# A decoder block of eight batches: the loop turned so that one batch's feed-forward stands beside the next batch's self-attention

## The chip, the cores and the metric

One core of a Trainium2 chip runs the whole kernel. The metric is the device time of one execution in microseconds, the median of three runs for the kernel before.

## The reference, cut to what matters

Eight batches of 512 tokens of width 256 go through self-attention (16 query heads of 16, 4 key heads), causal cross-attention (16 heads of 64) and a feed-forward part with a shared expert and 64 routed ones, each followed by a layer norm.

```python
def reference(x, ctx, ...):                      # x, ctx: (8, 512, 256) f32
    # self-attention
    q, k, v = x @ Wq + bq, x @ Wk + bk, x @ Wv + bv       # 16 heads of 16; 4 key heads
    attn = softmax(einsum('bghnd,bhsd->bghns', q, k) / 4.0)
    x = layernorm(x + (attn @ v) @ Wo + bo)
    # cross-attention, causal, 16 heads of 64
    scores = where(causal, einsum('bqhe,bkhe->bhqk', x @ W_Q + b_Q, ctx @ W_K + b_K) / 8.0, -inf)
    x = layernorm(x + (softmax(scores) @ (ctx @ W_V + b_V)) @ W_O + b_O)
    # feed-forward
    gu = x @ shared_gate_up_w
    shared = (silu(gu[:, :512]) * gu[:, 512:]) @ shared_down_w * sigmoid(x @ shared_gate_w)
    w, idx = top_k(softmax(x @ gate_w), 8)        # capacity 128 tokens an expert, 64 experts
    x = layernorm(x + shared + routed(x, w / sum(w), idx))
```

## The kernel before

Each engine runs a loop of eight turns, one a batch. A turn goes through self-attention, its projection and norm, the cross-attention in 32 steps, its projection and norm, the first products of the next batch ("head"), and the shared feed-forward part with the gate. After the loop come the routed experts and the last norm. Self-attention makes its scores twice: M for the row maxima (VectorE reduces them), X transposed for the exponentials (ScalarE). They go in 32 pairs of heads, M twelve pairs ahead of X, with the products PV1, SM and RS in between. Timelines, lists of events that every engine walks in order, set where each piece stands. The score banks S are used in turn by M, X, the cross-attention's steps and "up"; most other products take turns in the two banks of G.

Of the kernel before, what the change touches and what calls it, by code (L numbers as in the profile page):

```python
# [5 lines left out]
F32 = mybir.dt.float32  # L6
F32R = mybir.dt.float32r
# [17 lines left out]
FS = 512  # L25
FI = 128
# [12 lines left out]
def self_attention_timeline():  # L39

    pairs = [(g, i) for g in range(KV1) for i in range(2 * NT)]
    order, later = [], []
    for m in range(AHEAD):
        order.append(("M", pairs[m]))  # L50
        if m % 3 == 1:
            order.append(("V2", m // 3))
        if m == 2 * NT:
            order.append(("NT", 0))
    for x, (g, i) in enumerate(pairs):
        if x + AHEAD < len(pairs):
            order.append(("M", pairs[x + AHEAD]))
            if pairs[x + AHEAD][1] == 2 * NT - 1:
                later.append((x + 2, ("NT", pairs[x + AHEAD][0])))
# [9 lines left out]
    assert {event for _, event in later} == {("PV1", (KV1 - 1, NT - 1)), ("E1", KV1 - 1), ("SM", KV1 - 1), ("RS", KV1 - 1)}  # L69
    order += [("PV1", (KV1 - 1, NT - 1)), ("E1", KV1 - 1), ("V2", 4), ("SM", KV1 - 1), ("RS", KV1 - 1), ("V2", 5)]  # L70
    return order

CROSS = {"tensor": ("SKT", "SQT", "STV", "ST"),
         "scalar": ("TSK", "TSQ", "TSV", "TS"),  # L80
         "vector": ("SRTKp", "SRTQ", "SRTp", "SRT")}

BESIDE_STEPS = {STEPS: [("xT", 1), ("xT", 0)], STEPS + 1: [("cT", 1), ("cT", 0)]}


def cross_attention_timeline(engine):

    order = [("Q2", 0)]
    for n in range(STEPS + 3):
        u = n // NT
        order += BESIDE_STEPS.get(n, [])
        for letter in CROSS[engine][n % NT]:
# [13 lines left out]
            if letter == "p" and n < STEPS:  # L112
                order.append(("pick", EARLY + n // 2))
    return [event for event in order if event[0] != "pick" or event[1] < CAP // 8]


def head_timeline():

    return ([("xT", c) for c in range(DC)] + [("q1", c) for c in range(DC)] + [("k1", 0), ("v1", 0)] +
            [("cT", c) for c in range(DC)])  # L120


def batch_timeline(engine):

    t = self_attention_timeline()
    fill = [("V2", 6), ("V2", 7), ("K2", 0), ("K2", 1)]
    ln1 = [("ln1", 0), ("norm1", 0)]
    t += [("o1", i) for i in range(2)] + (ln1 + fill if engine == "vector" else fill + ln1)  # L130
    t += [("x1T", c) for c in range(DC)] + cross_attention_timeline(engine)
    t += [("o2", i) for i in range(2)] + [("ln2", 0)]
    head = [("q1", 0), ("q1", 1), ("k1", 0), ("v1", 0)]
    assert sorted(head + sum(BESIDE_STEPS.values(), [])) == sorted(head_timeline())
    if engine == "vector":
        head.insert(1, ("norm2", 0))
    else:
        head.append(("norm2", 0))
    t += head + [("x2T", c) for c in range(DC)]
    t += [("gate", 0), ("up", 0), ("up", 1), ("keys", 0), ("pick", 0), ("up", 2), ("pick", 1), ("up", 3), ("pick", 2)]  # L140
    t += [("down", 0), ("pick", 3), ("down", 1)]
    return t

USES = {"xT": ["xT"], "q1": ["q1"], "k1": ["k1"], "v1": ["v1"], "cT": ["cT"], "V2": ["V2"], "NT": ["nt"],
        "SM": ["sm"], "RS": ["rs"],
        "o1": ["o1"], "x1T": ["x1T"], "Q2": ["q2"], "K2": ["k2"], "PV2": ["PV2"], "o2": ["o2"], "x2T": ["x2T"],
        "gate": ["gate"], "keys": ["keys"], "down": ["down"]}


def build(nc, x, ctx, Wq1, bq1, Wk1, bk1, Wv1, bv1, Wo1, bo1, WQ, WK, WV, WO, bQ, bK, bV, bO,
          gate_w, sgate_w, sup_w, sdown_w, eup_w, edown_w, out):
    order = batch_timeline("tensor")
    head = head_timeline()

    g_first = {}
    for kind, n in head:
        for use in USES[kind]:
            g_first[use, n] = len(g_first)  # L160
    G0 = len(g_first)
    g_index = {}
    for kind, n in order:
        for use in USES.get(kind, []):
            g_index[use, n] = len(g_index)
    NG = len(g_index)
    assert NG % 2 == 0 and G0 % 2 == 0 and all((g_first[use] - g_index[use]) % 2 == 0 for use in g_first)
    s_index = {}
    for kind, n in order:
        if kind in ("M", "X", "S2", "up"):  # L170
            s_index[kind, n] = len(s_index)
    NS = len(s_index)

    HI_PARTS = ("q1", "k1", "K2", "Q2")
    hi_first = {event: i for i, event in enumerate([event for event in head if event[0] in HI_PARTS])}
    hi_index = {event: i for i, event in enumerate([event for event in batch_timeline("scalar") if event[0] in HI_PARTS])}
    assert NS % 2 == 0

    with ExitStack() as stack:
# [6 lines left out]
        def sem(name):  # L186
# [27 lines left out]
        sdownw = sb("sdownw", [P, FS // P, D])  # L214
# [14 lines left out]
        xs = sb("xs", [P, NT, D])  # L229
        cs = sb("cs", [P, NT, D])  # L230
        xT = sb("xT", [P, DC, SEQ])
        cT = sb("cT", [P, DC, SEQ])
        x1s = sb("x1s", [P, NT, D])
        x2s = sb("x2s", [P, NT, ROW])
        parts = sb("parts", [P, 2, 2, SEQ], F32R)
        q1st = sb("q1st", [P, 4, SEQ], F32R)
# [5 lines left out]
        q_slots = [q1st[:, :, :], parts[:, :, :, :].rearrange("p a b n -> p (a b) n"),  # L242
                   k2s[:, :, :, :].rearrange("p a b n -> p (a b) n")]
        KQ = 4 * HD1 + 1
# [3 lines left out]
        k1parts = v2s[0:KV1 * HD1, 0, :].rearrange("p (s n) -> p s n", s=2).bitcast(F32R)  # L248
        negmax1 = sb("negmax1", [P, 2, 4, NT])
# [3 lines left out]
        rwide = probs[:, 0, 0, :]  # L253
# [15 lines left out]
        gprob = probs[:, 0, 1, 0:NT * E].rearrange("p (t e) -> p t e", t=NT)  # L269
        grest = probs[:, 1, 0, 0:NT * E].rearrange("p (t e) -> p t e", t=NT)  # L270
        keyv = probs[:, 1, 1, 0:NT * E].rearrange("p (t h e) -> p t h e", t=2, h=2)
# [7 lines left out]
        hid = pT[:, 0, 0, :, :]  # L279
        tnh = pT[:, 0, 1, 0:2, :]  # L280
        y0s = pT[:, 0, 1, 2:4, :].rearrange("p a (b n) -> p (a b) n", b=2)
# [27 lines left out]
        zero_row = zero[0:1, :].rearrange("p (o n) -> p o n", o=1).to_broadcast([1, 4, SEQ])  # L309
# [8 lines left out]
        passed = sem("passed")  # L318
        x_in = sem("x_in")
# [15 lines left out]
        q1_in = [sem(f"q1_in{i}") for i in range(3)]  # L335
        nm_in = [sem(f"nm_in{i}") for i in range(3)]
# [58 lines left out]
        FIRST = None  # L395

        def g_uses(b, use, n):

            return g_first[use, n] + 1 if b is FIRST else G0 + b * NG + g_index[use, n] + 1

        def g_done_count(b, k):

            return 1 + k // 2 + 1 if b is FIRST else 1 + (G0 // 2) + b * (NG // 2) + k // 2 + 1

        def g_written(eng, b, use, n):

            eng.wait_ge(g_ready, g_uses(b, use, n))

        def head_no(b):

            return 0 if b is FIRST else b + 1

        def g_landed(eng, b, use, n):

            g = (g_first if b is FIRST else g_index)[use, n]
            eng.wait_ge(g_done[g % 2], g_done_count(b, g))

        def g_bank(use, n):
            return G[:, g_index[use, n] % 2, :]

        def g_sem(use, n):
            return g_done[g_index[use, n] % 2]


        def s_written(eng, b, kind, n, bank=1):

            eng.wait_ge(s_ready, 2 * (b * NS + s_index[kind, n]) + bank + 1)

        def s_landed(eng, b, *steps):


            need = {}
            for step in steps:
                k = s_index[step]
                need[k % 2] = max(need.get(k % 2, 0), k // 2 + 1)
            for k, count in sorted(need.items()):
                eng.wait_ge(s_done[k][1], 1 + b * (NS // 2) + count)

        def s_slot(kind, n):
            return S[:, s_index[kind, n] % 2, :, :]  # L440

        def s_sem(kind, n, bank):
            return s_done[s_index[kind, n] % 2][bank]
# [9 lines left out]
        CONSTS = 14  # L453
# [6 lines left out]
        def turn(eng, copy, b, n):  # L460
# [3 lines left out]
            eng.wait_ge(t_ready, step_no(b, n) + 1)  # L464
            if u >= 2:

                g_written(eng, b, "PV2", u - 2)
# [6 lines left out]
        def _(sp):  # L474
            def load_x(batch):
                sp.dma_start(xs[:], x[batch].rearrange("o (t p) d -> p (o t) d", p=P)).then_inc(x_in, 16)
# [972 lines left out]
```

## Time and profile before

| | |
|---|---|
| median of 3 runs (lowest to highest) | 2442.97 us (2441.04 to 2445.51) |
| the profiled execution: time, span | 2443.2 us, 2441.5 us |
| TensorE (PE) busy | 2051.8 us, 84% |
| VectorE (DVE) busy | 1408.9 us, 58% |
| ScalarE (ACT) busy | 965.8 us, 40% |
| mean granted TensorE clock | 0.945 |
| chain that ended last | PE 56%, DVE 15%, issue 12%, DMA 7%, ACT 7% |
| 720 to 730 us (cross-attention): PE, DVE, ACT busy | 9.82, 9.16, 5.20 us |
| 840 to 850 us (feed-forward ends, next self-attention begins) | 7.39, 7.19, 0.59 us |
| 880 to 890 us (self-attention) | 9.90, 8.15, 5.47 us |

Busy times are those in which an engine's instructions run. A matmul's record can overlap the one before it, so a group's busy time is less than its count times its mean where several run side by side. A float32 product of TensorE is recorded as two matmuls. Idle time of an engine matters only where the others wait for it.

### The profile page before, as it was taken

The numbers are of one execution on the slowest core, as the hardware profiler recorded it, in microseconds if no ns is written. First come the engines' busy times: TensorE is split into PE (matmuls) and PEld (weight loads), VectorE is DVE, ScalarE is ACT, GpSimd is POOL, SyncE is SP. The second block draws the span as 40 slices with busy tenths as digits, with TensorE's granted clock in tenths as the row PEclk, the third lists the DMA queues.
The fourth block names the chain that finished last, engine by engine and source line by source line (L and its number), as shares of the span: only waits on it lengthen the run. The fifth ranks groups of instructions, "written<-read, shape, count | busy, mean of one in ns | idle before, by whom it ended". The sixth has DMA issues, their size and how long they took to land.

```text
span 2441.5 us, 34233 instructions
## 1 busy us (share of the span) xinstructions
PE 2051.8 (84%) x10431; PEld 1211.2 (50%) x10431; DVE 1408.9 (58%) x3309; ACT 965.8 (40%) x2336; POOL 276.6 (11%) x259
## 2 busy tenths in 40 slices
PE   5988898988988898989998898889898899856561
PEld 2455545554555445554555454554555445535450
DVE  4467474847475555847384647656584738553334
ACT  1646144532554163523453155515362345402223
POOL 3000000000000000000000000000000000007885
PEclk8999999999999999999999899989999999979986
DMA  8200400013000400040000300040003100058987
GB/s 217 71 1 1 85 19 1 1 37 66 3 1 1 94 10 1 1 85 19 1 1 25 71 10 1 1 94 10 1 1 69 35 1 1 9 120 221 215 206 234
DMA packets 81236, 124.83 MB, mean 51 GB/s; under 512 B 11548, under 2 KB 54812, under 8 KB 80392
## 3 DMA queue, kind: packets, MB, share of 16 engines
q1 hardware_dynamic: 65208, 89.43, 15.2%
q0 software_dynamic: 15824, 32.94, 6.0%
q8 instruction: 96, 1.57, 0.3%
q14 instruction: 108, 0.88, 0.1%
HBM read 83.34 MB, written 38.44 MB: 50 GB/s over the span
## 4 chain that ended last, share of the span: by engine, by line
PE 56%; DVE 15%; issue 12%; DMA 7%; ACT 7%; POOL 1%; SPq 1%; DVEq 1%; ACTq 0%; POOLq 0%
PE G L761 25%; DMA sum<-xT,idx_add 6%; PE T L841 5%; PE T L910 5%; PE S L761 5%; PE S L831 4%; PE S L818 4%; DVE negmax L1244 3%; DVE negmax L1147 3%; ACT probs L1022 3%; PE S L900 2%; ACT parts L1062 2%; PE G L918 2%; PE G L855 1%; DVE pT L468 1%
## 5 line engine op out<-in xcount | busy, mean ns | idle before, releaser
L1244 DVE TENSOR_REDUCE negmax<-S 128x1 f32<-128x512 f32 x512 | 322.8, 684 | 114.1 <-PE S L818 87.5
L1082 ACT ACTIVATE pT<-S 128x512 f32<-128x512 f32 x512 | 276.5, 598 | 180.7 <-PE S L831 178.9
L1022 ACT ACTIVATE probs<-S,negmax 128x128 f32<-128x128 f32 (+3 forms) x512 | 265.0, 527 | 173.6 <-DVE negmax L1147 172.7
L910 PE MATMUL T<-ident,probs 128*128 128x128 f32 x1280 | 190.8, 280 | 78.2 <-DVE probs L1156 37.9
L910 PEld LDWEIGHTS T<-ident,probs 128*128 128x128 f32 x1280 | 139.2, 141 | 194.2 <-DVE probs L1156 148.8
L1147 DVE TENSOR_REDUCE negmax<-S 128x2 f32<-128x256 f32 (+3 forms) x256 | 209.0, 816 | 30.0 <-PE S L900 30.0
L668 POOL TENSOR_SCALAR varps<-mv 128x4 f32<-128x4 f32 x16 | 3.7, 230 | 1734.7 <-DVE mv L1169 1734.7
L900 PE MATMUL S<-k2s,parts 64*128 64x128 f32 (+3 forms) x1536 | 188.2, 350 | 0.0
L761 PE MATMUL G<-xT,wq 128*128 128x512 f32 x328 | 176.3, 668 | 10.6 <-ACT xT L1010 10.6
L1156 DVE TENSOR_SCALAR probs<-probs,rrow 128x128 f32<-128x128 f32 (+3 forms) x512 | 174.9, 384 | 9.1
L761 PE MATMUL G<-wo,zT 128*128 128x256 f32 x768 | 169.0, 380 | 7.0 <-ACT zT L1012 7.0
L468 ACT COPY pT<-T 128x512 f32<-128x512 f32 (+1 forms) x128 | 102.4, 800 | 161.4 <-PE T L910 160.5
L761 PEld LDWEIGHTS G<-wo,zT 128*128 128x128 f32 x768 | 145.3, 190 | 31.6 <-issue 12.6
L918 PE MATMUL G<-pT,v2s 128*64 128x512 f32 (+3 forms) x1024 | 152.0, 439 | 8.8 <-ACT pT L468 8.8
L1010 ACT COPY v2s<-G 128x512 f32<-128x512 f32 x48 | 28.2, 587 | 308.9 <-PE G L761 308.9
L818 PE MATMUL S<-k1st,q1st 128*128 128x512 f32 x256 | 113.2, 517 | 33.5 <-DVE negmax L1244 17.8
L841 PE MATMUL T<-pT,v1s 128*32 128x512 f32 x1024 | 136.4, 604 | 0.4
L761 PE MATMUL G<-wv,cT 128*128 128x512 f32 x256 | 131.7, 645 | 0.0
L900 PEld LDWEIGHTS S<-k2s,parts 64*128 64x128 f32 x1536 | 114.7, 186 | 29.1
L761 PE MATMUL S<-xT,supw 128*128 128x512 f32 x256 | 125.9, 649 | 0.1
L761 PE MATMUL G<-cT,wk 128*128 128x512 f32 x256 | 124.0, 612 | 0.0
L1142 DVE SCALAR_TENSOR_TENSOR parts<-G,bqc,parts 128x512 fp32r<-128x512 f32 x64 | 48.1, 751 | 125.6 <-ACT parts L1062 125.6
(174 smaller groups left out, 3012.4 us busy)
## 6 DMA issues: line engine op xcount, KB each, us to landing
zT<-fn_expert_gate_up_w_dram SPq DMA_DIRECT2D x64, 256.0 KB, 3.4
q_parts<-parts SPq DMA_DIRECT2D x36, 256.0 KB, 2.2
q1st<-q_parts SPq DMA_DIRECT2D x68, 128.0 KB
pT<-L_ffn_expert_down_w_dram SPq DMA_DIRECT2D x64, 128.0 KB, 3.8
token_table<-x2s POOLq DMA_DIRECT2D x8, 640.0 KB, 8.2
xs<-in_x_dram SPq DMA_DIRECT2D x9, 512.0 KB, 6.7
cs<-in_ctx_dram SPq DMA_DIRECT2D x9, 512.0 KB, 9.2
k1st<-k_parts SPq DMA_DIRECT2D x36, 128.0 KB, 3.6
```

What stands on the lines that cost most here:

```text
L468: copy(pT[:, u % 2, :, 0:nk, qt * P:(qt + 1) * P], T[:, :, 0:nk * P].rearrange("p j (k n) -> p j k n", k=nk)).then_inc(pt_ready, 1)
L761: last = nc.tensor.matmul(dst, a, m, start=(i == 0), stop=(i == n - 1))
L818: nc.tensor.matmul(scores(b, "M", n, j), q_slots[g % 3][:, 2 * (i % 2) + j, (i // 2) * P:(i // 2 + 1) * P], k1st[:, g, :], start=True, sto ...
L841: at = nc.tensor.matmul(T[32 * h:32 * h + 32, g % 2, :], v1s[:, kt, g, :], p1[:, kt, h, :], start=(kt == 0), stop=(kt == NT - 1), skip_gro ...
L900: i = nc.tensor.matmul(banks[j][:, 0:w], parts[rows, u % 2, qpart, qt * P:(qt + 1) * P], k2s[rows, u % 2, kpart, 0:w], start=False, stop=( ...
L910: i = nc.tensor.transpose(T[:, j, kt * P:(kt + 1) * P], probs[:, n % 3, j, kt * P:(kt + 1) * P], ident[:])
L918: i = nc.tensor.matmul(dst[64 * j:64 * j + 64, kt * P:SEQ], v2s[:, kt, h * HD2:(h + 1) * HD2], pT[:, n % 2, j, kt, kt * P:SEQ], start=(kt ...
L1022: nc.scalar.activation(probs[:, n % 3, j, 0:w], s_slot("S2", n)[:, j, 0:w], ACT.Exp, bias=negmax[:, n % 4, j:j + 1], accum_out=rowsum[:, n ...
L1082: nc.scalar.activation(p1[:, i // 2, 2 * (i % 2) + j, :], s_slot("X", n)[:, j, :], ACT.Exp).then_inc(s_sem("X", n, j), 1)
L1147: nc.vector.tensor_reduce(negmax[:, n % 4, :], s_slot("S2", n)[:, :, 0:w], AX_X, ALU.max, negate=True).then_inc(nm_ready, 1)
L1156: i = nc.vector.tensor_scalar(probs[:, n % 3, j, 0:w], probs[:, n % 3, j, 0:w], rrow[:, n % 4, j:j + 1], None, ALU.mult)
L1244: nc.vector.tensor_reduce(negmax1[:, g % 2, h:h + 1, i // 2], s_slot("M", n)[:, j, :], AX_X, ALU.max, negate=True).then_inc(s_sem("M", n, ...
```

## The change

The loop now has seven turns between a first stage and a last one. A turn begins with a batch's cross-attention, with the head of the next batch inside its steps. Then the next batch's self-attention starts, and this batch's projection, norm, gate and shared feed-forward part stand among its pairs: o2, norm and x2T beside the first M, the gate and the V products beside the first X, the feed-forward products (ug, uu) and down among the last 16 pairs.

```diff
+def loop_stage(engine):
+    t = [("x1T", c) for c in range(DC)]
+    t += cross_attention_timeline(engine, {7: [HEAD[0]], 11: [HEAD[1]], 15: [HEAD[2]], 19: [HEAD[3]]},
+                                  {STEPS + 1: [("M", PAIRS[0])], STEPS + 2: [("M", PAIRS[1])]})
+    t += [("o2h", 0)]
+    t += self_attention_timeline(2, {
+        3: [("o2", 0)], 5: [("o2h", 1)], 7: [("o2", 1)], 9: [("V2", 0), ("ln2", 0)], 10: [("V2", 1), ("norm2", 0)],
+        11: [("x2T", 0), ("x2T", 1), ("V2", 2)]}, {
+        1: [("gate", 0)], 3: [("V2", 3)], 5: [("keys", 0)], 7: [("V2", 4)], 10: [("V2", 5)], 13: [("V2", 6)],
+        16: [("ug", 0)], 17: [("uu", 0)], 19: [("ug", 1)], 20: [("uu", 1)], 21: [("pick", 0)], 22: [("ug", 2)], 23: [("uu", 2)],
+        24: [("pick", 1)], 25: [("ug", 3)], 26: [("uu", 3)], 27: [("pick", 2)], 28: [("down", 0)], 29: [("pick", 3)],
+        30: [("down", 1)]})
+    return t + first_norm(engine, [("V2", 7), ("K2", 0), ("K2", 1)])
```

The keys mean: in the first table the M after which the events stand, in the second the X. The feed-forward products move from the S banks to the G banks (ug and uu are the halves of "up"). The output projection o2 is cut into halves by token tile.

The operands of the self-attention scores are laid out anew. Before, all 128 rows held one head's four partial products (4 x 16 rows, one row for the maxima, the rest zero). Now rows 0 to 48 hold one head and rows 64 to 112 another, each with three partial products; the product of the two low parts is left out.

```diff
-                        for j in range(2):
-                            nc.tensor.matmul(scores(b, "M", n, j), q_slots[g % 3][:, 2 * (i % 2) + j, (i // 2) * P:(i // 2 + 1) * P],
-                                             k1st[:, g, :], start=True, stop=True).then_inc(s_ready, 1)
+                    for j in range(2):
+                        rows = slice(64 * j, 64 * j + KS)
+                        nc.tensor.matmul(scores(at, "M", n, j), q_slots[g][rows, i % 2, (i // 2) * P:(i // 2 + 1) * P],
+                                         k1st[rows, g, :], start=True, stop=True).then_inc(s_ready, 1)
...
-                            nc.tensor.matmul(scores(b, "X", n, j), k1st[:, g, (i // 2) * P:(i // 2 + 1) * P],
-                                             q_slots[g % 3][:, 2 * (i % 2) + j, :], start=True, stop=True).then_inc(s_ready, 1)
+                        rows = slice(64 * j, 64 * j + KS + 1)
+                        nc.tensor.matmul(scores(at, "X", n, j), k1st[rows, g, (i // 2) * P:(i // 2 + 1) * P],
+                                         q_slots[g][rows, i % 2, :], start=True, stop=True).then_inc(s_ready, 1)
```

The inputs x and ctx also come turned from the host, so that their transposes on TensorE and the copies on ScalarE fall away.

```diff
+            def load_turned(batch):
+                sp.dma_start(xT[:], turned_x[batch].rearrange("o (c p) n -> p (o c) n", p=P)).then_inc(xt_in, 16)
...
             def load_c(batch):
-                sp.dma_start(cs[:], ctx[batch].rearrange("o (t p) d -> p (o t) d", p=P)).then_inc(c_in, 16)
+                sp.dma_start(cT[:], ctx[batch].rearrange("o (c p) n -> p (o c) n", p=P)).then_inc(c_in, 16)
...
-                if kind == "xT":
-                    pe.wait_ge(x_in, 16 * (head_no(b) + 1))
-                    transposed(b, "xT", n, xs)
-                elif kind == "cT":
-                    pe.wait_ge(c_in, 16 * (head_no(b) + 1))
-                    transposed(b, "cT", n, cs)
```

## Rows read from the trace of the kernel before

**Rows 1.** Costliest groups, whole run: out<-in, shapes, count | busy us, mean ns | idle, releaser
```profile
L1244 DVE TENSOR_REDUCE negmax<-S 128x1 f32<-128x512 f32 x512 | 322.8, 684 | 114.1 <-PE S L818 87.5
...
L900 PE MATMUL S<-k2s,parts 64*128 64x128 f32 (+3 forms) x1536 | 188.2, 350 | 0.0
...
L818 PE MATMUL S<-k1st,q1st 128*128 128x512 f32 x256 | 113.2, 517 | 33.5 <-DVE negmax L1244 17.8
```

**Rows 2.** The same view of 778 to 845 us, projection, head and feed-forward
```profile
L761 PE MATMUL S<-xT,supw 128*128 128x512 f32 x32 | 15.8, 649 | 0.0
L761 PE MATMUL G<-wo,zT 128*128 128x256 f32 x64 | 14.1, 380 | 0.9 <-ACT zT L1012 0.9
...
L761 PE MATMUL G<-sdownw,pT 128*128 128x256 f32 x32 | 7.2, 382 | 2.4 <-DVE pT L1324 2.4
```

**Rows 3.** Chain of waits, 770 to 950 us: start us, length us, what
```profile
782.90 14.07 PE G L761 x64
...
917.64 15.51 PE G L761 x52
```

More of the change, by code:

```diff
@@ L1 @@
+from collections import namedtuple
 from contextlib import ExitStack
@@ L25 @@
 FS = 512
+FU = FS // P
 FI = 128
@@ L36, with self_attention_timeline @@
 TURNS = E // EU
-def self_attention_timeline():
-    pairs = [(g, i) for g in range(KV1) for i in range(2 * NT)]
+PAIRS = [(g, i) for g in range(KV1) for i in range(2 * NT)]
+def self_attention_timeline(begun, beside_m, beside_x):
     order, later = [], []
[L49 to L53, printed above, removed]
-            order.append(("NT", 0))
[L55 to L59, printed above, removed]
+    for m in range(begun, AHEAD):
+        order.append(("M", PAIRS[m]))
+        if m == 2 * NT + 1:
+            order.append(("NT", 0))
+        order += beside_m.get(m, [])
+    for x, (g, i) in enumerate(PAIRS):
+        if x + AHEAD < len(PAIRS):
+            order.append(("M", PAIRS[x + AHEAD]))
+            if PAIRS[x + AHEAD][1] == 2 * NT - 1:
+                later.append((x + 2, ("NT", PAIRS[x + AHEAD][0])))
         order.append(("X", (g, i)))
@@ L67, in self_attention_timeline, with first_norm, cross_attention_timeline @@
             later += [(x + 3, ("E1", g)), (x + 5, ("SM", g)), (x + 7, ("RS", g))]
[L69 to L89, printed above, removed]
+        order += beside_x.get(x, [])
+    last = KV1 - 1
+    assert {event for _, event in later} == {("PV1", (last, NT - 1)), ("E1", last), ("SM", last), ("RS", last)}
+    return order + [("PV1", (last, NT - 1)), ("E1", last)] + beside_x.get("E1", []) + [("SM", last), ("RS", last)]
+def first_norm(engine, fill):
+    ln1 = [("ln1", 0), ("norm1", 0)]
+    return [("o1", i) for i in range(2)] + (ln1 + fill if engine == "vector" else fill + ln1)
+CROSS = {"tensor": ("SKT", "SQT", "STV", "ShT"),
+         "scalar": ("TSK", "TSQ", "TSV", "TSh"),
+         "vector": ("SRTKp", "SRTQ", "SRTp", "SRTh")}
+def cross_attention_timeline(engine, beside, tail):
     order = [("Q2", 0)]
@@ L113, in cross_attention_timeline @@
                 order.append(("pick", EARLY + n // 2))
+            if letter == "h":
+                order += beside.get(n, [])
+        order += tail.get(n, [])
     return [event for event in order if event[0] != "pick" or event[1] < CAP // 8]
[L117 to L141, printed above, removed]
-    return t
@@ L146 @@
[L146 to L149, printed above, removed]
-def build(nc, x, ctx, Wq1, bq1, Wk1, bk1, Wv1, bv1, Wo1, bo1, WQ, WK, WV, WO, bQ, bK, bV, bO,
[L153 to L177, printed above, removed]
@@ new lines, in last_stage @@
+def last_stage(engine):
+    t = [("x1T", c) for c in range(DC)] + cross_attention_timeline(engine, {}, {})
+    t += [("o2h", 0), ("o2", 0), ("o2h", 1), ("o2", 1), ("ln2", 0), ("norm2", 0)] + [("x2T", c) for c in range(DC)]
+    t += [("gate", 0), ("ug", 0), ("uu", 0), ("ug", 1), ("uu", 1), ("keys", 0), ("pick", 0), ("ug", 2), ("uu", 2), ("pick", 1),
+          ("ug", 3), ("uu", 3), ("pick", 2), ("down", 0), ("pick", 3), ("down", 1)]
+    return t
+G_USES = ("q1", "k1", "v1", "V2", "NT", "SM", "RS", "o1", "x1T", "Q2", "K2", "PV2", "o2h", "x2T", "gate", "keys", "ug", "uu", "down")
@@ new lines, with numbered, stage @@
+S_USES = ("M", "X", "S2")
+HI_PARTS = ("q1", "k1", "K2", "Q2")
+Stage = namedtuple("Stage", "g s hi half_g half_s base_hi batch after")
+def numbered(events, kinds):
+    return {event: i for i, event in enumerate([event for event in events if event[0] in kinds])}
+def build(nc, x, ctx, Wq1, bq1, Wk1, bk1, Wv1, bv1, Wo1, bo1, WQ, WK, WV, WO, bQ, bK, bV, bO,
+          gate_w, sgate_w, sup_w, sdown_w, eup_w, edown_w, turned_x, out):
+    tables = {}
+    for name, timeline in (("first", first_stage), ("loop", loop_stage), ("last", last_stage)):
+        tables[name] = [numbered(timeline("tensor"), G_USES), numbered(timeline("tensor"), S_USES),
+                        numbered(timeline("scalar"), HI_PARTS)]
+        assert len(tables[name][0]) % 2 == 0 and len(tables[name][1]) % 2 == 0
+    def stage(name, number, batch, after):
+        before = [0, 0, 0]
+        if name != "first":
+            step = [len(t) for t in tables["loop"]]
+            start = [len(t) for t in tables["first"]]
+            before = [start[0] // 2 + number * (step[0] // 2), start[1] // 2 + number * (step[1] // 2),
+                      start[2] + number * step[2]]
+        return Stage(*tables[name], *before, batch, after)
+    FIRST = stage("first", 0, None, 0)
+    LAST = stage("last", B - 1, B - 1, None)
@@ L418, in g_bank, with g_written, g_landed @@
[L418 to L429, printed above, removed]
+        def g_written(eng, at, use, n):
+            eng.wait_ge(g_ready, 2 * at.half_g + at.g[use, n] + 1)
+        def g_landed(eng, at, use, n):
+            g = at.g[use, n]
+            eng.wait_ge(g_done[g % 2], 1 + at.half_g + g // 2 + 1)
@@ new lines, in g_bank, with g_sem, earlier_stage_read, earlier_stage_issued @@
+        def g_bank(at, use, n):
+            return G[:, at.g[use, n] % 2, :]
+        def g_sem(at, use, n):
+            return g_done[at.g[use, n] % 2]
+        def earlier_stage_read(eng, at):
+            for parity in range(2):
+                eng.wait_ge(g_done[parity], 1 + at.half_g)
+        def earlier_stage_issued(eng, at):
+            eng.wait_ge(g_ready, 2 * at.half_g)
+            eng.wait_ge(s_ready, 4 * at.half_s)
+        def s_written(eng, at, kind, n, bank=1):
+            eng.wait_ge(s_ready, 4 * at.half_s + 2 * at.s[kind, n] + bank + 1)
@@ L518, in spread_parts @@
-            def spread_parts(b):
+                for j in range(2):
+                    for blk, part in enumerate((0, 1, 0)):
+                        row = 64 * j + blk * HD1
+                        sp.dma_start(q_slots[g][row:row + HD1, :, :].bitcast(F32),
+                                     q_parts[part, 4 * g * HD1:4 * (g + 1) * HD1, :].rearrange("(a j d) n -> j d a n", j=2, d=HD1)[j]
+                                     ).then_inc(q1_in[g], 16)
+            def spread_parts(at):
                 for c in range(DC):
-                    g_landed(sp, b, "q1", c)
+                    g_landed(sp, at, "q1", c)
@@ new lines, in spread_parts @@
+                g_landed(sp, at, "k1", 0)
+                sp.dma_start(k_parts.rearrange("s r n -> r s n"), k1parts[:].bitcast(F32)).then_inc(kparts_out, 16)
+                sp.wait_ge(kparts_out, 16 * (at.after + 1))
+                for j in range(2):
+                    for blk, part in enumerate((0, 0, 1)):
+                        row = 64 * j + blk * HD1
+                        sp.dma_start(k1st[row:row + HD1, :, :].bitcast(F32),
+                                     k_parts[part].rearrange("(h d) n -> d h n", d=HD1)).then_inc(k1_in, 16)
@@ new lines, in _ @@
+            load_x(slice(0, 1))
+            sp.dma_start(bo1r[:], bo1.rearrange("(o n) -> o n", o=1).to_broadcast([P, D])).then_inc(w_bias, 16)
+            sp.wait_ge(ones_done, 1)
+            spread_parts(FIRST)
+            for g in range(2, KV1):
+                load_group(g)
+            load_cross()
+            for g in range(KV1):
+                place_maxima(FIRST, g)
+            with sp.Fori(0, B - 1) as b:
+                at = stage("loop", b, b, b + 1)
+                earlier_stage_issued(sp, at)
+                load_turned(bass.ds(b + 1, 1))
+                g_written(sp, at, "x1T", 1)
+                sp.wait_ge(base2, b + 1)
+                load_x(bass.ds(b + 1, 1))
+                spread_parts(at)
+                g_written(sp, at, "K2", UNITS - 1)
+                load_c(bass.ds(b + 1, 1))
+                s_written(sp, at, "S2", STEPS - 1)
+                for g in range(2, KV1):
+                    load_group(g)
+                for g in range(KV1):
+                    place_maxima(at, g)
@@ new lines, in part @@
+            def part(at, kind, n):
+                if kind == "k1":
+                    residual1(at.after)
+                elif kind == "ln1":
+                    inverse_deviation(2 * at.after)
+                    pool.wait_ge(ln_done, (2 * at.after + 1) * NT)
+                    nc.gpsimd.tensor_tensor(x2s[:, :, 0:D], x1s[:], bo2r[:].rearrange("p (o n) -> p o n", o=1).to_broadcast([P, NT, D]),
+                                            ALU.add).then_inc(base2, 1)
+                elif kind == "ln2":
+                    inverse_deviation(2 * at.batch + 1)
+                elif kind == "keys":
+                    pool.wait_ge(keyv_done, 1 + at.batch + 1)
+                    rows = bass.ds(at.batch * SEQ, SEQ)
+                    pool.dma_start(table[rows, :].rearrange("(t p) n -> p t n", p=P), x2s[:]).then_inc(table_out, 16)
+                elif kind == "down" and n == 1:
+                    pool.wait_ge(y0_done, 2 * (at.batch + 1))
+                    rows = bass.ds(at.batch * SEQ, SEQ)
+                    pool.dma_start(sums[0][rows, :].rearrange("(t p) n -> p t n", p=P), x2s[:, :, 0:D]).then_inc(y0_out, 16)
+                    for stored in (table_out, y0_out):
+                        pool.wait_ge(stored, 16 * (at.batch + 1))
+                    pool.sem_inc(batch_out, 1)
@@ L653, in _ @@
+            pool.wait_ge(w_bias, 16)
+            residual1(0)
             pool.wait_ge(w_cross, 16 * W_CROSS)
@@ new lines, in _ @@
+            for kind, n in HEAD:
+                part(FIRST, kind, n)
+            pe.wait_ge(consts, CONSTS)
+            pe.wait_ge(ones_done, 1)
+            for kind, n in first_stage("tensor"):
+                if (kind, n) not in HEAD:
+                    part(FIRST, kind, n)
+            with pe.Fori(0, B - 1) as b:
+                at = stage("loop", b, b, b + 1)
+                for kind, n in loop_stage("tensor"):
+                    part(at, kind, n)
+            for kind, n in last_stage("tensor"):
+                part(LAST, kind, n)
@@ L1113, in hidden @@
+            for kind, n in first_stage("scalar"):
+                if (kind, n) == ("M", PAIRS[0]):
+                    a.wait_ge(consts, CONSTS)
+                part(FIRST, kind, n)
+            with a.Fori(0, B - 1) as b:
+                at = stage("loop", b, b, b + 1)
+                for kind, n in loop_stage("scalar"):
+                    part(at, kind, n)
+            for kind, n in last_stage("scalar"):
+                part(LAST, kind, n)
             def hidden(r, s):
@@ L1198, in head_part, with gate, link, wide @@
-            def head_part(b, kind, n):
+            nc.vector.memset(k1st[:].bitcast(F32), 1.0).then_inc(ones_done, 1)
+            def gate(at):
+                g_written(v, at, "gate", 0)
+                logits = g_bank(at, "gate", 0)[:, 0:NT * (E + 1)].rearrange("p (t e) -> p t e", t=NT)[:, :, 0:E]
+                nc.vector.tensor_reduce(gneg[:], logits, AX_X, ALU.max, negate=True).then_inc(gmax_done, 1)
+                g_landed(v, at, "gate", 0)
+                v.wait_ge(keyv_done, 1 + at.batch)
+                GS = 10
+                done = [0]
+                def link(i):
+                    done[0] += 1
+                    i.then_inc(gate_step, 1)
+                    v.wait_ge(gate_step, at.batch * GS + done[0])
+                    alone(v)
+                def wide(t):
+                    return t.rearrange("p (t o) -> p t o", o=1).to_broadcast([P, NT, E])
+                link(nc.vector.tensor_scalar(sig[:], gtmp[:, :, 0], 1.0, 0.5, ALU.add, ALU.mult))
+                link(nc.vector.reciprocal(gtmp[:, :, 1], gsum[:]))
+                link(nc.vector.tensor_tensor(gprob[:], gexp[:], wide(gtmp[:, :, 1]), ALU.mult))
+                for t in range(NT):
+                    i = nc.vector.max(top8[:, t, :], gprob[:, t, :])
+                link(i)
+                for t in range(NT):
+                    i = nc.vector.match_replace(grest[:, t, :], top8[:, t, :], gprob[:, t, :], -1.0)
+                link(i)
+                link(nc.vector.reduce_sum(gtmp[:, :, 2], top8[:], AX_X))
+                link(nc.vector.reciprocal(gtmp[:, :, 3], gtmp[:, :, 2]))
+                link(nc.vector.tensor_tensor(gprob[:], gprob[:], wide(gtmp[:, :, 3]), ALU.mult))
+                link(nc.vector.scalar_tensor_tensor(out=x2s[:, :, D:ROW], in0=grest[:], scalar=0.0, in1=gprob[:],
+                                                    op0=ALU.is_lt, op1=ALU.mult))
+                for t in range(NT):
+                    i = nc.vector.tensor_scalar(keyv[:, t % 2, t // 2, :], grest[:, t, :], 0.0, token_key[:, t:t + 1], ALU.is_lt, ALU.mult)
+                link(i)
+                nc.vector.tensor_scalar(token_key[:], token_key[:], -float(SEQ), None, ALU.add).then_inc(keyv_done, 1)
+                assert done[0] == GS, done
@@ L1340, in _ @@
+            for kind, n in first_stage("vector"):
+                if (kind, n) == ("M", PAIRS[0]):
+                    v.wait_ge(consts, CONSTS)
+                part(FIRST, kind, n)
+            with v.Fori(0, B - 1) as b:
+                at = stage("loop", b, b, b + 1)
+                for kind, n in loop_stage("vector"):
+                    part(at, kind, n)
+            for kind, n in last_stage("vector"):
+                part(LAST, kind, n)
             for r in range(EARLY, CAP // 8):
@@ L1444 @@
         args.append(nc.dram_tensor(f"in_{name}_dram", a.shape, _mybir.dt.from_np(a.dtype), kind="ExternalInput").ap())
+    turned = _np.ascontiguousarray(_np.asarray(inputs["x"]).transpose(0, 2, 1))
+    arrays["in_x_turned_dram"] = turned
+    args.append(nc.dram_tensor("in_x_turned_dram", turned.shape, _mybir.dt.from_np(turned.dtype), kind="ExternalInput").ap())
     out = nc.dram_tensor("out_0_dram", (B, SEQ, D), F32, kind="ExternalOutput").ap()
```

926 lines of the change are left out of this document (409 added, 517 removed).

## The prediction

> TensorE sets the pace of the loop over the batches. One batch takes about 263 us: the cross-attention, then 138 us from its end to the end of self-attention's last product, then some 26 us of fill and norm. The chain of waits runs through TensorE at both borders [rows 3].
>
> Removed from TensorE. A self-attention score product holds it 113.2/256 = 0.44 us [rows 1]; 128 of them are 56 us a batch at most, and I read about 49 us. After the change two run on separate row halves. The cross-attention's scores already do so: 1536 at a mean of 350 ns are busy only 188.2 us [rows 1]. So I take off half, 24.5 us a batch, and about 2 us for the turned inputs. That is some 210 us over eight batches.
>
> Not all of it reaches the end. The maxima cost VectorE 0.684 us each, 1.37 us a pair [rows 1]. Beside the pairs that still have a maximum, TensorE's own work falls to about that, so VectorE takes over there, and the gate's chain of small VectorE steps now holds up the maxima behind it. Moved in beside the pairs are the output projection, 14.1 us, the feed-forward products, 15.8 us, and down, 7.2 us [rows 2]. TensorE's content of the merged stage is about 105 us, and VectorE's 77 us. With stalls of 10 to 15 us I put the stage at 117 us for 138 us: 21 us less. The cross-attention pays some 4 us for the head's products, and the fill gives 2 us. So each of seven turns gains about 19 us, 133 us in all. The first self-attention and the last batch, without a needless head, give some 35 us. 2443 - 133 - 35 = 2275 us.
>
> The strongest way to the other side: the in-order engines wait for each other inside the merged stage, at the gate's chain and at the two G banks, for longer than the halved products give back, so that the stage takes 145 us; the time is then about 2470 us.
>
> I predict 2275 us, between 2215 and 2340 us; faster 0.95, within 0.2% 0.01, slower 0.04.

## The result

In what follows, o2 is the output projection behind the cross-attention. The fill is the group of products that ends self-attention: its output projection, and V2 and K2 (values and keys of the cross-attention) beside the norm. M are the score products for the row maxima, X those for the exponentials.

The changed kernel takes 2476.61 us (median of four runs, 2468.72 to 2480.85) against 2444.24 us (median of four): ratio 1.013, with a 95% interval from 1.0099 to 1.0161. It is slower by about 32 us. The profiled executions have spans of 2467.0 us and 2441.5 us. The mean granted TensorE clock fell from 0.945 to 0.897.

The page of the changed kernel: busy time and granted clock, the chain, and the groups that answer to [rows 1]. L1257 is the reduction of the maxima, L885 the cross-attention's scores, L794 the products for the maxima.

```profile
PE 2033.3 (82%) x10259; PEld 1130.9 (46%) x10259; DVE 1382.9 (56%) x3299; ACT 942.6 (38%) x2297; POOL 272.2 (11%) x257
...
PEclk7799899988999899988898899989898899878996
...
PE 56%; DVE 17%; issue 10%; DMA 7%; ACT 7%; POOL 1%; DVEq 1%; SPq 0%; ACTq 0%; POOLq 0%
...
L1257 DVE TENSOR_REDUCE negmax<-S 128x1 f32<-128x512 f32 x512 | 325.4, 683 | 216.9 <-PE S L794 213.5
...
L885 PE MATMUL S<-k2s,parts 64*128 64x128 f32 (+3 forms) x1536 | 194.0, 359 | 0.0
...
L794 PE MATMUL S<-k1st,q1st 48*128 48x512 f32 x256 | 73.3, 528 | 72.4 <-DVE negmax L1257 58.6
```

The 256 products of L794 hold TensorE 73.3 us where 113.2 us stood before. TensorE now waits 58.6 us for VectorE ahead of this group (17.8 us before). And yet TensorE's busy time over the whole run fell by only 18.5 us, since much of it ran at a lower clock.

Instructions of TensorE by group in one merged stage, 799.08 to 927.38 us of the changed kernel. The first three answer to [rows 2], and none of them got cheaper; the last four are the score products.

```profile
L753 PE MATMUL G<-xT,supw 128*128 128x512 f32 x32 | 15.8, 615 | 0.1
L753 PE MATMUL G<-wo,zT 128*128 128x256 f32 x64 | 14.9, 385 | 0.5 <-ACT zT L1008 0.5
...
L753 PE MATMUL G<-sdownw,zT 128*128 128x256 f32 x32 | 7.3, 382 | 0.0
...
L794 PE MATMUL S<-k1st,parts 48*128 48x512 f32 x32 | 11.1, 514 | 3.0 <-DVE negmax L1257 2.5
L808 PE MATMUL S<-q1st,k1st 49*128 49x512 f32 x32 | 9.2, 446 | 0.0
L808 PE MATMUL S<-parts,k1st 49*128 49x512 f32 x32 | 7.9, 470 | 0.0
L794 PE MATMUL S<-k1st,q1st 48*128 48x512 f32 x28 | 7.7, 509 | 8.2 <-DVE negmax L1257 8.1
```

With 1.0 us for the pairs inside the cross-attention these are 36.9 us a turn. Before, from 782.90 to 917.64 us, the same products held TensorE 48.2 us: 26.9 for the maxima, 21.3 for X.

The chain of waits of the changed kernel, 776 to 955 us, at the two borders that [rows 3] show for before:

```profile
799.08 3.69 PE G L753 x16
...
927.38 13.81 PE G L753 x44
```

So o2 to fill takes 128.3 us where it took 134.7 us (782.90 to 917.64). Fill to the next o2 takes 141.5 us (657.57 to 799.08) where it took 129.7 us (653.24 to 782.90). The turn grew from 264.4 to 269.8 us. Windows of these two stretches, first the kernel before, then the changed one (busy us of PE, PEld, DVE, ACT, POOL, then granted clock, DMA share, GB/s):

```profile
653.24:782.90 129.66, 114.06 (x678) 67.12 (x676) 88.36 (x212) 66.68 (x177) 3.64 (x3) 0.99 0.00 1
782.90:917.64 134.74, 123.06 (x527) 69.76 (x528) 71.83 (x147) 46.08 (x94) 5.18 (x5) 0.96 0.22 47
```

```profile
657.57:799.08 141.51, 124.21 (x684) 72.56 (x685) 91.74 (x221) 65.42 (x174) 5.97 (x4) 0.92 0.15 39
799.08:927.38 128.30, 112.44 (x502) 55.28 (x503) 66.21 (x139) 44.95 (x93) 2.86 (x4) 0.91 0.03 10
```

The clock is lower in both stretches. Where it falls in the merged stage, windows of 4 us show. VectorE works through the gate's chain, TensorE has nothing to do from 836 to 840 us, and the clock stands at 0.50 ahead of that pause and even when TensorE is fully busy again:

```profile
832.00:836.00 4.00, 2.76 (x12) 1.92 (x11) 0.78 (x3) 1.89 (x11) 0.00 (x0) 0.50 0.00 0
836.00:840.00 4.00, 0.00 (x0) 0.00 (x0) 2.95 (x17) 0.43 (x1) 0.00 (x0) 0.50 0.00 0
840.00:844.00 4.00, 1.71 (x4) 0.78 (x4) 3.28 (x10) 0.26 (x1) 0.83 (x1) 0.50 0.10 35
844.00:848.00 4.00, 4.00 (x12) 1.27 (x12) 0.41 (x1) 0.83 (x2) 0.00 (x0) 0.50 0.37 131
```

More telling is the first self-attention, whose order is nearly the same in both kernels. Windows of 60 to 75 and 75 to 90 us, first before, then the changed kernel:

```profile
60.00:75.00 15.00, 14.44 (x60) 6.68 (x58) 10.08 (x16) 9.42 (x19) 2.11 (x4) 0.93 0.93 292
75.00:90.00 15.00, 14.73 (x81) 7.85 (x80) 11.05 (x19) 8.68 (x17) 0.00 (x0) 1.00 0.13 16
```

```profile
60.00:75.00 15.00, 13.93 (x48) 4.41 (x41) 6.77 (x11) 5.98 (x12) 1.06 (x2) 0.50 0.76 253
75.00:90.00 15.00, 14.64 (x56) 5.25 (x53) 7.05 (x13) 6.03 (x12) 0.00 (x0) 0.50 0.00 1
```

From 75 to 90 us TensorE is recorded busy for 14.7 of 15 us before and 14.6 now. At 1.00 it gets through 81 matmuls, at 0.50 through 56. Idle time inside these windows does not tell the two apart.

### The profile page after: what moved, and what is told of

It reads as the page before. It is cut to its first block, busy times and chain, and to the rows that moved or that the text cites. A ratio compares the mean times of both kernels' runs of the same rounds, so it can differ in the third digit from the quotient of the medians.

```text
span 2467.0 us, 33566 instructions
## 1 busy us (share of the span) xinstructions
PE 2033.3 (82%) x10259; PEld 1130.9 (46%) x10259; DVE 1382.9 (56%) x3299; ACT 942.6 (38%) x2297; POOL 272.2 (11%) x257
## 4 chain that ended last, share of the span: by engine, by line
PE 56%; DVE 17%; issue 10%; DMA 7%; ACT 7%; POOL 1%; DVEq 1%; SPq 0%; ACTq 0%; POOLq 0%
PE G L753 28%; DMA sum<-xT,idx_add 6%; PE T L818 5%; PE G L903 5%; PE T L895 4%; PE S L794 4%; DVE negmax L1137 3%; ACT probs L1018 3%; PE S L885 3%; DVE negmax L1257 3%; PE S L808 3%; DVE probs L1146 2%; PE G L832 1%; DVE pT L458 1%; DVE found L1175 1%
## 5 line engine op out<-in xcount | busy, mean ns | idle before, releaser
L1257 DVE TENSOR_REDUCE negmax<-S 128x1 f32<-128x512 f32 x512 | 325.4, 683 | 216.9 <-PE S L794 213.5
L895 PE MATMUL T<-ident,probs 128*128 128x128 f32 x1280 | 201.6, 291 | 96.5 <-DVE probs L1146 49.4
L895 PEld LDWEIGHTS T<-ident,probs 128*128 128x128 f32 x1280 | 151.2, 148 | 211.2 <-DVE probs L1146 139.2
L753 PE MATMUL G<-wo,zT 128*128 128x256 f32 x768 | 189.3, 405 | 9.8 <-DVE zT L1267 5.5
L885 PE MATMUL S<-k2s,parts 64*128 64x128 f32 (+3 forms) x1536 | 194.0, 359 | 0.0
L903 PE MATMUL G<-pT,v2s 128*64 128x512 f32 (+3 forms) x1024 | 169.4, 477 | 4.3 <-ACT pT L458 4.3
L753 PEld LDWEIGHTS G<-wo,zT 128*128 128x128 f32 x768 | 152.8, 203 | 43.4 <-issue 14.7
L818 PE MATMUL T<-pT,v1s 128*32 128x512 f32 x1024 | 154.7, 679 | 1.9 <-ACT pT L1061 1.9
L753 PE MATMUL G<-x1T,wq 128*128 128x512 f32 x256 | 145.7, 697 | 11.3 <-ACT x1T L1006 11.3
L753 PE MATMUL G<-wv,cT 128*128 128x512 f32 x256 | 146.6, 702 | 2.1 <-ACT xT L1006 1.7
L885 PEld LDWEIGHTS S<-k2s,parts 64*128 64x128 f32 x1536 | 119.1, 193 | 30.6 <-issue 3.1
L794 PE MATMUL S<-k1st,q1st 48*128 48x512 f32 x256 | 73.3, 528 | 72.4 <-DVE negmax L1257 58.6
L753 PE MATMUL G<-xT,supw 128*128 128x512 f32 x256 | 128.0, 626 | 4.1 <-DVEq L1304 3.1
L903 PEld LDWEIGHTS G<-pT,v2s 128*64 128x64 f32 x1024 | 72.7, 147 | 98.6 <-issue 81.8
```

The costliest lines, as they stand in the source:

```text
L753: last = nc.tensor.matmul(dst, a, m, start=(i == 0), stop=(i == n - 1))
L794: nc.tensor.matmul(scores(at, "M", n, j), q_slots[g][rows, i % 2, (i // 2) * P:(i // 2 + 1) * P], k1st[rows, g, :], start=True, stop=True) ...
L818: i = nc.tensor.matmul(T[32 * h:32 * h + 32, g % 2, :], v1s[:, kt, g, :], p1[:, kt, h, :], start=(kt == 0), stop=(kt == NT - 1), skip_grou ...
L885: i = nc.tensor.matmul(banks[j][:, 0:w], parts[rows, u % 2, qpart, qt * P:(qt + 1) * P], k2s[rows, u % 2, kpart, 0:w], start=False, stop=( ...
L895: i = nc.tensor.transpose(T[:, j, kt * P:(kt + 1) * P], probs[:, n % 3, j, kt * P:(kt + 1) * P], ident[:])
L903: i = nc.tensor.matmul(dst[64 * j:64 * j + 64, kt * P:SEQ], v2s[:, kt, h * HD2:(h + 1) * HD2], pT[:, n % 2, j, kt, kt * P:SEQ], start=(kt ...
```

## The experiments

The windows stand at 0.50 or 1.00, or between the two where the clock changed inside: 0.50 is 1.2 GHz and 1.00 is 2.4 GHz. Two theories stood at the start: the clock (with what lowers it open, the rows in use or the gaps), and the turned timeline itself.

### The kernel before, with its pairs side by side

```diff
-  q_slots[g % 3][:, 2 * (i % 2) + j, ...],  k1st[:, g, :]
+  q_slots[g % 3][64 * j:64 * j + 64, 2 * (i % 2) + j, ...],  k1st[64 * j:64 * j + 64, g, :]      # M; X alike
```

> The kernel before, with its timeline and layout kept, but every self-attention score product reads rows 0 to 63 for the first head of a pair and rows 64 to 127 for the second, so that the two run side by side as in the changed kernel (the second head's scores are then no scores, and the first head's lack the row of maxima). Theory A (the paired products save TensorE work, but the half-used array or the gaps beside it keep TensorE's granted clock down, and this eats the gain): granted clock falls from 0.945 to 0.92 or less and the time falls by less than 60 us. Theory B (pairing gives its full price and the loss is all in the turned timeline): clock stays near 0.945 and the time falls by about 13.6 us a batch, some 100 us, to 2335 us.

Measured: 2464.86 us, ratio to before 1.0046 (1.003 to 1.0063), granted clock 0.925 (the kernel before beside it: 2454.01 us, 0.942). Pairing alone, in the old timeline, gained nothing. One stretch of its self-attention, 870 to 880 us, and the one after it:

```profile
870.00:880.00 10.00, 9.29 (x33) 2.59 (x31) 4.62 (x8) 4.19 (x9) 0.00 (x0) 0.53 0.00 1
880.00:900.00 20.00, 18.41 (x111) 7.54 (x112) 15.42 (x26) 12.82 (x25) 0.00 (x0) 1.00 0.17 28
```

TensorE is 93% busy in the one and 92% in the other. Theory B falls: the clock went down and nothing was gained. Theory A is much nearer, though the clock stayed just above its 0.92 and the time rose by 11 us. It had left open whether the rows or the gaps lower the clock, and so does this run.

### The kernel before, all score products on 64 rows, one after the other

```diff
-  q_slots[g % 3][:, ...],  k1st[:, g, :]
+  q_slots[g % 3][0:64, ...],  k1st[0:64, g, :]      # M; X alike
```

> The kernel before, every self-attention score product reading rows 0 to 63 for both heads, so that they run one after the other as before but on half the rows (the second head's scores lack the row of maxima as the first's do). If the number of rows in use is what holds the clock down, the granted clock falls below 0.93 in self-attention and the kernel is slower than before by 20 us or more. If only idle spells of TensorE do, clock and time are those of the kernel before within 5 us.

Measured: 2697.76 to 2759.82 us in four runs, granted clock 0.842 in the fastest and 0.815 in the slowest; they fall apart by too much for a ratio, and I use the fastest. Even that is 244 us over before (2454.01 us beside it), and nothing differs but the rows that a product reads. Of the rows left out, 64 holds the maxima (X alone needs it), and 65 to 127 meet zeros in the keys' operand. The first self-attention, and 40 us of the third, from the execution of 2741.43 us:

```profile
60.00:75.00 15.00, 15.00 (x41) 7.39 (x42) 6.54 (x11) 6.63 (x13) 2.84 (x5) 0.50 0.88 288
75.00:90.00 15.00, 15.00 (x47) 6.44 (x45) 7.63 (x12) 6.99 (x13) 0.00 (x0) 0.50 0.22 36
90.00:120.00 30.00, 30.00 (x95) 14.88 (x88) 11.69 (x19) 10.37 (x20) 0.00 (x0) 0.50 0.00 1
...
700.00:740.00 40.00, 39.44 (x217) 18.54 (x219) 17.81 (x31) 26.35 (x51) 0.00 (x0) 1.00 0.03 5
```

From 60 to 120 us TensorE has no gap, and the clock never leaves 0.50. Idle spells in that time do not explain it. But the rows in use do not settle it alone: in the third self-attention the same products on 64 rows ran at 1.00, and TensorE got through 217 matmuls in 40 us, where the first self-attention has 95 in the last 30 us shown. With narrow products the low clock can last; what decides whether it does, no run here shows.

### The changed kernel, both heads on rows 0 to 48

```diff
-                        rows = slice(64 * j, 64 * j + KS)
+                        rows = slice(0, KS)               # M; for X slice(0, KS + 1)
```

> The changed kernel, both heads of a pair on rows 0 to 48, so that their products run one after the other; the second head's scores repeat the first's operands. TensorE has 13.6 us a batch more to do. If the clock was lost to gaps in TensorE's work, the granted clock rises above 0.92 and the time grows by less than 30 us over 2477 us, or even falls; if the clock has nothing to do with it and TensorE sets the pace, the time grows by 70 to 110 us.

Measured: 2557.47 us, ratio 1.042 (1.0391 to 1.0449), clock 0.888. That is 81 us over the changed kernel: the answer that I had set down for a clock that plays no part. But the expectation was badly drawn, since this edit fills gaps and halves the rows in use at once. It gets its meaning from the last run, on all 128 rows. Its first self-attention, where TensorE has no gap either:

```profile
60.00:75.00 15.00, 15.00 (x46) 5.95 (x45) 6.45 (x10) 6.08 (x13) 0.00 (x0) 0.50 0.65 219
75.00:90.00 15.00, 15.00 (x45) 7.75 (x45) 6.45 (x10) 5.90 (x11) 0.00 (x0) 0.50 0.00 0
90.00:120.00 30.00, 30.00 (x92) 14.09 (x92) 11.08 (x19) 10.49 (x21) 0.00 (x0) 0.50 0.00 1
```

### The changed kernel, not merged

The turn has the same parts. The projection, the norm, the gate, the feed-forward products and down stand ahead of the next self-attention, in the order of the last stage:

```diff
-    t += [("o2h", 0)]
-    t += self_attention_timeline(2, {3: [("o2", 0)], ...}, {1: [("gate", 0)], ..., 30: [("down", 1)]})
+    t += [("o2h", 0), ("o2", 0), ("o2h", 1), ("o2", 1), ("ln2", 0), ("norm2", 0)] + [("x2T", c) for c in range(DC)]
+    t += [("gate", 0), ("ug", 0), ("uu", 0), ..., ("down", 0), ("pick", 3), ("down", 1)]
+    t += self_attention_timeline(0, {1: [("V2", 0)], 4: [("V2", 1)], 7: [("V2", 2)], 10: [("V2", 3)]},
+                                 {"E1": [("V2", 4)], 31: [("V2", 5)]})
```

> The changed kernel with the feed-forward part, the projection and the norm put whole ahead of the next self-attention inside the turn; the V products stand as before; everything else (paired layout, turned inputs, head inside the cross-attention) stays. If the merged stage is what costs (the gate's chain holding up the maxima, the low clock after it), this is faster than 2477 us by 20 us or more. If merging is a gain that something else eats, it is slower than 2477 us by 20 us or more.

Measured: 2559.3 to 2615.84 us in four runs, clock 0.889 to 0.860; again I use the fastest. It is 83 us slower than the changed kernel, so with these narrow products merging is a gain. That does not clear the turned timeline: the sum below shows that the low clock makes up most of what this run lost, and unmerged with full rows was not tried. Without the full-row feed-forward products beside them, the paired scores can run long at the low clock, here 30 us of one self-attention, from the execution of 2605.77 us:

```profile
925.00:955.00 30.00, 28.12 (x95) 9.60 (x95) 16.72 (x27) 14.44 (x28) 0.00 (x0) 0.56 0.00 1
```

### The changed kernel, all 64 rows of each half

```diff
-                        rows = slice(64 * j, 64 * j + KS)          # X: KS + 1
+                        rows = slice(64 * j, 64 * j + 64)          # M and X; q1st and parts set to 0 once at the start
```

> The changed kernel with each head's self-attention score product reading all 64 rows of its half (rows 49 to 63 and 113 to 127 too, which add the same amount to all scores of a query, and row 48 in the maxima as well, so that the softmax stays what it is), the two heads still side by side; nothing else moves, and each product streams the same 512 columns, so TensorE's work in time is that of the changed kernel. If the rows in use hold the clock (64 + 64 in place of 48 + 48 and 49 + 49), the granted clock rises from 0.894 to 0.92 or more and the time falls from 2477 us to 2350 to 2430 us. If the turned timeline with its waits is the cause, clock and time stay within 0.5% of the changed kernel's.

Measured: 2453.64 us, ratio 1.002 (1.0003 to 1.0038), clock 0.9045. The direction is as expected, the size is not: the clock rose by 0.01 and the time fell by 23 us. Fifteen or sixteen rows more in each half take back 23 us; measured each against the kernel before beside it, 32 us over have become 4 us over. The results are those of the changed kernel, so other values in the scores are not the reason. The first self-attention again:

```profile
60.00:75.00 15.00, 12.38 (x53) 3.84 (x49) 7.73 (x12) 6.64 (x13) 0.00 (x0) 0.73 0.68 230
75.00:90.00 15.00, 14.38 (x85) 6.23 (x81) 11.50 (x19) 8.86 (x18) 0.00 (x0) 0.93 0.01 2
```

### The changed kernel, all 128 rows, one after the other

```diff
-                        rows = slice(64 * j, 64 * j + KS)          # X: KS + 1
+                        rows = slice(0, P)                         # M and X; k1st set to 0, q1st and parts too, at the start
```

> The changed kernel with each self-attention score product on all 128 rows, one after the other as in the kernel before (both heads' rows are summed and the maxima row counts for nothing, so the values are others). TensorE has 13.6 us a batch more to do than in the changed kernel. If rows in use hold the clock, the granted clock is 0.94 or more, and the turned timeline shows its own worth against the kernel before: 2380 to 2430 us, faster than the changed kernel in spite of more work. If the clock is not decided by rows, the time is that of the run with both heads one after the other on rows 0 to 48, about 2557 us.

Measured: 2440.57 us, ratio 0.9959 (0.9941 to 0.9977), clock 0.925. It is faster than the changed kernel by 36 us although TensorE has more to do. Beside the run on rows 0 to 48, which has the same products in the same order at the same length, it is faster by 117 us. Its first self-attention:

```profile
60.00:75.00 15.00, 11.39 (x53) 4.64 (x49) 7.71 (x12) 6.77 (x14) 0.54 (x2) 0.95 0.73 243
75.00:90.00 15.00, 14.80 (x75) 8.10 (x72) 10.62 (x18) 8.05 (x16) 0.00 (x0) 0.93 0.01 2
```

The clock did not come back to the 0.943 of before, and with full rows the rest of the change is worth only 9 us, not the 20 to 70 that I expected. Its merged stage, o2 to fill, goes from 789.14 to 916.15 us: 127.0 us, 1.3 us less than the changed kernel's. TensorE waits for VectorE there as well (groups of 786.5 to 916.15 us, the last pieces of the cross-attention included):

```profile
L794 PE MATMUL S<-k1st,parts 128*128 128x512 f32 x32 | 14.7, 516 | 1.5 <-DVE negmax L1259 0.9
...
L794 PE MATMUL S<-k1st,q1st 128*128 128x512 f32 x30 | 12.1, 502 | 7.6 <-DVE negmax L1259 7.5
```

What pairing gives where nothing has to be waited for, the chains show. Four products for the maxima between two pieces of o2, first the changed kernel, then this one:

```profile
807.09 0.66 PE S L794 x4
```

```profile
797.22 0.92 PE S L794 x4
```

### The sum over the loop

From 60 us to the start of the last output projection, in windows of 5 us: PE busy times clock is its work at full clock, PE busy times (1 - clock) what the low clock adds, the rest is idle. These are estimates, worked out from the windows of each profiled execution. The profiled executions lie 20 us apart between the changed kernel and the one on 128 rows (spans 2467.0 and 2447.0 us), where the medians lie 36 us apart:

| us | rows of a score product | up to | work | added by the low clock | idle |
|---|---|---|---|---|---|
| before | 128 | 2110 | 1780 | 65 | 205 |
| before, pairs side by side | 64 + 64 | 2135 | 1732 | 109 | 234 |
| changed | 48 + 48 | 2140 | 1688 | 140 | 252 |
| changed, 64 rows a half | 64 + 64 | 2120 | 1689 | 117 | 254 |
| changed, 128 rows | 128 | 2120 | 1727 | 95 | 238 |
| changed, one after the other on 48 | 48 | 2230 | 1775 | 177 | 218 |
| changed, not merged | 48 + 48 | 2275 | 1694 | 250 | 270 |

The change took 92 us of work from TensorE. The low clock added 75 us and idling 47 us. Of these 75 us of low clock, 45 go when the score products read all rows (140 to 95), and 30 stay (95 against 65). Between the two runs one after the other, on 48 and on 128 rows, the low clock is 82 us of the 110; 48 us are more work for the same products, which nothing here explains.

Where in the loop does it stand? The same estimate in windows of 1 us, cut at the starts of fill and o2, over the seven turns (length, and in brackets what the low clock adds, us):

| | 60 us to the first fill | fill to o2, cross-attention | o2 to fill, self-attention | last fill to last o2 |
|---|---|---|---|---|
| before | 59 (1) | 911 (15) | 955 (52) | 130 (2) |
| changed | 65 (15) | 989 (68) | 896 (55) | 134 (11) |
| changed, 64 rows a half | 58 (5) | 986 (64) | 884 (43) | 135 (11) |
| changed, 128 rows | 60 (2) | 983 (62) | 885 (26) | 135 (11) |

The rows act on the columns with self-attention in them. From fill to o2 the three kernels of the new timeline agree within 6 us, 72 to 78 us above before, and with all rows in use the low clock there still adds 62 us. Unmerged, where the pairs that stood at its end are gone, that stretch is no shorter either: 143.3 us from 706.25 to 849.52 us in the execution of 2605.77 us, and 140.1 us a turn later.

## Why the prediction was wrong

The forecast was 2275 us, between 2215 and 2340 us; measured were 2477 us, on the other side of the kernel before: 32 us slower and not 168 us faster.

**The main cause.** The new kernel saves TensorE work, and TensorE loses more than that again, most of it by running longer at its low clock. The median granted clock fell from 0.943 to 0.894. Over the loop, worked out from the profiled windows, TensorE's work at full clock fell by 92 us; the low clock gave 75 us back and idling another 47 us. Two things are behind that low clock.

The first is shown by experiment. The new self-attention score products read 48 or 49 rows in each half of the array instead of all 128. With nothing changed in the new kernel but that they read all 128 rows again, one after the other, it took 2440.57 us, 36 us less, at a clock of 0.925, and was 9 us faster than the kernel before beside it (2449.93 us). With all 64 rows of each half in use, side by side, it took 2453.64 us. The plainest pair is the new kernel with the score products one after the other, on 48 and on 128 rows: 2557.47 against 2440.57 us, with the same products in the same order. In the kernel before, products on 64 rows, one after the other, cost 244 us at the least. Full rows take 45 of the 75 us of low clock away.

The second is the new timeline around the cross-attention, and its inner cause is not shown. From the fill (the products of self-attention's own output projection and those beside the norm behind it) to the output projection behind the cross-attention, seven turns went from 911 to 989 us, and with all 128 rows in the score products they still took 983 us, 62 us of it low clock. Of the 78 us more, 53 are the low clock, 12 idling and 12 work. That is more than the 59 us that the seven stretches with self-attention gave (955 to 896 us).

**That TensorE sets the pace: right in the main.** TensorE is busy for 82% of the time (84% before) and holds 56% of the chain that ended last in both kernels. But the prediction counted TensorE's work in microseconds, as if they were of one length. The step that failed first is this one: what the edit does to the clock had no term at all, and it came to 75 us over the loop.

**The cross-attention, 4 us for the next batch's first products (the head), 2 us less fill, so 2 us a turn: wrong.** It was 11 us a turn, 78 in seven where the prediction had 14. The fill shrank as forecast (15.5 to 13.9 us). The head's products hold TensorE 7.9 us there and not 4, though other products left the stretch, so that the work rose by only 1.5 us in the turn looked at. That turn went from 129.7 to 141.5 us, and its mean clock fell from 0.99 to 0.92: by windows of 1 us, 8.5 us of it is the low clock, 2 us idling and 1.5 us work. Behind the fill TensorE now idles 3.6 us of ten, where it idled 2.7 us, and the low clock reaches into the next ten (670 to 690 us, before and then the new kernel):

```profile
670.00:680.00 10.00, 7.27 (x28) 3.47 (x29) 3.66 (x10) 3.10 (x10) 0.00 (x0) 0.83 0.00 1
680.00:690.00 10.00, 8.63 (x53) 5.03 (x52) 8.26 (x19) 5.24 (x15) 0.00 (x0) 1.00 0.00 0
```

```profile
670.00:680.00 10.00, 6.44 (x16) 2.38 (x14) 2.89 (x7) 2.90 (x5) 3.91 (x3) 0.72 0.36 110
680.00:690.00 10.00, 8.93 (x38) 4.84 (x38) 5.54 (x15) 3.12 (x12) 0.79 (x1) 0.60 0.01 2
```

**The merged stage, 117 us for 138 us: wrong.** From output projection to fill it went from 134.7 to 128.3 us in that turn, 6.4 us less and not 21; over seven turns it was 59 us, 8 us a turn. TensorE was busy for 112.4 us in it, where the prediction had 105. Half a dozen microseconds stand in plain sight: while VectorE walked through the gate's chain (the small steps that choose the experts), TensorE stood still from 836 to 840 us, and the clock was 0.50 until 848 us. Before, the feed-forward products ran beside that chain. Merging itself was no mistake as long as the products are narrow: with the feed-forward part put back ahead of the self-attention the new kernel took 2559 us at the least, 83 us more.

**Halved score products, 24.5 us a batch: mis-sized.** Measured were 11.3 us (48.2 to 36.9 us in one turn). The 0.44 us that the prediction halved is the busy time of products that often stand alone, waiting for a bank, so a part of it is latency, which pairing does not shorten. In the new kernel two X products alone hold the chain 0.66 us on all rows, one after the other, and 0.43 us as a pair; four products for the maxima 0.92 us and 0.66 us. Neither is half. By groups, the products for the maxima went from 26.9 to 19.8 us a turn and X from 21.3 to 17.1 us, a part of it at the low clock, where a product is longer. Records overlap their neighbours, so not all of that reaches TensorE's total: between the new kernel on all rows and as built, its work over the loop fell by 39 us, 5 us a batch. The Trainium skill's page "TensorE: Matmul & The Clock Gate" has formulas that give, for a 512-column matmul in bf16, an estimate of 379 ns for one alone ("Single matmul latency") and of 216 ns from one isolated matmul to the next ("Back-to-back issue gap"). The traces here, in another data type, come near both: 387 ns for the shortest product of the kernel before, and 230 ns each in the run of four on all rows in the new one (280 ns each in a run of four X in the kernel before).

**The first self-attention and the last batch, 35 us less: wrong.** The first fill began at 118.8 us before and at 124.8 us now, and from the last fill to the end it was 456.7 and 457.7 us. In the first self-attention TensorE stood at 0.50 from 60 to 90 us.

**The rival at 2470 us.** The prediction named one way to a slower kernel: waits inside the merged stage that stretch it to 145 us, for 2470 us in all. The measured time is near that number by accident. The stage took 128 us.

**Pairing with nothing else, as a check.** In the old timeline, pairs side by side on 64 + 64 rows took 2464.86 us, 1.0046 of before. Work fell by 48 us, low clock and idling rose by 44 and 29 us.

The same page, under "What's actually happening", says that the clock gate goes by how busy TensorE has lately been, with 1.2 GHz as the lower level. The two levels agree. Busy time as recorded decides less than that sentence suggests: with narrow products one after the other, TensorE was recorded busy for all of 60 us, and the clock stood at 0.50 throughout. Nor do the rows decide alone: in the third self-attention of that same kernel, on the same 64 rows, TensorE was busy for 39.4 of 40 us at 1.00.

What stays open: with full rows the new kernel is only 9 us faster than before (0.9959), although TensorE has some 50 us less work over the loop. Idling (33 us more) and low clock (30 us more) take it. Which of the pieces that moved brings the clock down between fill and output projection was not tried, and neither was what the gate's chain is worth by itself.

## What to carry to other kernels

Before narrowing products to fewer rows so that they run side by side, look at the granted clock and not at the busy time alone: in the new kernel, one after the other, reading all 128 rows took 2441 us and reading 48 took 2557 us. Do not price a pair at half of two products' busy time, where they wait for something; here pairs gave 28 to 35% of what two or four products take in a row. Compare the stages one by one, and their clocks, before naming one cause: a stage that nobody meant to slow down lost 78 us here. And when two stages are merged, look for the one long chain on another engine that used to have independent work beside it, and keep that work there.

## What the runs showed of the hardware

- At 93 to 100% recorded busy time TensorE stood at 0.50 or at 1.00, and the rows that the score products read had a part in it. From 75 to 90 us of the first self-attention: in the old timeline 1.00 with 128 rows, 1.00 with 64 + 64, 0.50 with 64 alone; in the new one 0.93 with 128 rows, 0.93 with 64 + 64, 0.50 with 48 + 48 and 0.50 with 48 alone.
- Narrow rows did not force the low clock. In one execution with 64 rows, one product after the other, the first self-attention ran at 0.50 (183 matmuls from 60 to 120 us), the third at 1.00 (217 matmuls from 700 to 740 us).
- Rows that hold only zeros on one side did not count as unused: the kernel before read 63 such rows and one for the maxima, and without them it lost 244 us or more.
- Matmuls of 512 columns on separate halves of the array gained less than half: two held the chain for 0.43 us as a pair and 0.66 us one after the other, four for 0.66 and 0.92 us.
- The two kernels with the lowest clocks also varied most from run to run: 2698 to 2760 us with 64 rows, 2559 to 2616 us unmerged, where the kernel before stayed within 2441 to 2457 us.
